# Halved staging loads, wider spacing of side work and stores, and one exponential over both heads of an attention step

## The edit

Each row load into `xst` becomes two loads of 1024 columns with a semaphore each; a half is loaded again once VectorE has read that half, and VectorE waits for halves. The list of side jobs is laid out anew: the next row's loads stand beside the last reads of this row. The delays of D3 to D7 and N1 to N6 grow by two or three ticks, and the stores of K and its differences (KS) come one tick later. In the first two groups, the differences of K (G) go alternately to VectorE and GpSimd; before, all were on VectorE. Where a step's scores are 512 or 384 wide and not of the odd masked kind, ScalarE takes both heads in one exponential, which waits for both scores and frees both halves of `s_ps` at its end.

```diff
     def difference(self):
...
         if cc == 3:
-            self.now(("KS", n))
+            self.at(1, "KS", n)
...
     def use(self, e):
...
         if kind == "x":
-            self.jobs += [("L1", e, 0), ("L1", e, 1), ("L2", e), None, ("L4", e, 0), ("L4", e, 1)]
-            if e >= 7:
-                self.jobs += [("X", e + 1), None, None, None]
+            after = e + 4 if e == 4 else e + 1
+            xs = [[("X", after, 0)], [("X", after, 1)]] if e == 4 or e >= 8 else [[], []]
+            self.jobs += [[("L1", e, 0)], [("L1", e, 1)], [("L2", e)], [], []]
+            self.jobs += [[("L4", e, 0)] + xs[0], [("L4", e, 1)] + xs[1]]
+            if e >= 8:
+                self.jobs += [[], [], []]
         elif kind == "w1":
-            self.jobs += [("W1", e, 0), ("W1", e, 1), ("X", e + 1), None, None, None]
+            self.jobs += [[("W1", e, 0), ("X", e + 1, 0)], [("W1", e, 1), ("X", e + 1, 1)], [], [], []]
         else:
-            self.jobs += [("W2", e, i) for i in range(4)] + [("WS", e)]
-            if e + 1 < len(XUSES):
-                self.jobs += [("X", e + 1), None, None]
+            xs = [[("X", e + 1, 0)], [("X", e + 1, 1)]] if e + 1 < len(XUSES) else [[], []]
+            self.jobs += [[("W2", e, 0)], [("W2", e, 1)] + xs[0], [("W2", e, 2)], [("W2", e, 3)] + xs[1] + [("WS", e)]]
+            self.jobs += [[], [], [], []]
...
-            self.at(3, "N1", u[1], u[2])
+            self.at(5, "N1", u[1], u[2])
         if kind == "O" and u[2] == 3:
-            for i, later in ((2, 4), (3, 6), (4, 7), (5, 9), (6, 10)):
+            for i, later in ((2, 6), (3, 8), (4, 9), (5, 11), (6, 12)):
...
-            for i, later in ((3, 4), (4, 4), (5, 8), (6, 12), (7, 12)) if a < NA - 1 else ((3, 1), (4, 1), (5, 2), (6, 4), (7, 4)):
+            for i, later in ((3, 7), (4, 7), (5, 10), (6, 14), (7, 14)) if a < NA - 1 else ((3, 1), (4, 1), (5, 2), (6, 4), (7, 4)):
...
-                    _inc(sp.dma_start(xst[s][:], src[128 * i:128 * (i + 1), :]), xld[s], 16)
+                    _inc(sp.dma_start(xst[s][:, 1024 * half:1024 * half + 1024],
+                                      src[128 * i:128 * (i + 1), 1024 * half:1024 * half + 1024]), xld[s][half], 16)
...
                 elif kind == "G":                       # GpSimd
                     n, q = e[1:]
-                    if UNITS[n][1] < 2:
+                    if UNITS[n][1] < 2 and x % 2 == 0:
                         continue
...
-                    elif q0 > 128:
+                    else:
                         a_.wait_ge(tS.sem, 2 * k + 2)
                         _inc(a_.activation(pt[:, k % NP, :, q0:512], s_ps[:, :, q0:512], AF.Exp), aE, 2)
-                    else:
-                        a_.wait_ge(tS.sem, 2 * k + 1)
-                        _inc(a_.activation(pt[:, k % NP, 0, q0:512], s_ps[:, 0, q0:512], AF.Exp), aE)
-                        a_.wait_ge(tS.sem, 2 * k + 2)
-                        _inc(a_.activation(pt[:, k % NP, 1, q0:512], s_ps[:, 1, q0:512], AF.Exp), aE)
...
                 elif kind == "G":                       # VectorE
                     n, q = e[1:]
-                    if UNITS[n][1] >= 2:
+                    x = kidx(n)
+                    if UNITS[n][1] >= 2 or x % 2:
                         continue
```

More of the change, by code:

```diff
@@ L230, in job @@
         if self.jobs:
-            e = self.jobs.pop(0)
-            if e:
+            for e in self.jobs.pop(0):
                 self.now(e)
@@ L378, in fill @@
                 e = XUSES.index(("x", 4 * u[1] + u[2]))
-                while ("L4", e, 1) in self.jobs:
+                while any(("L4", e, 1) in x for x in self.jobs):
                     self.job()
@@ L405, in build @@
         for e in range(4):
-            self.add("X", e)
+            self.add("X", e, 0)
+            self.add("X", e, 1)
         for e in range(5):
@@ L414, in build @@
                 self.add("L4", e - 1, 1)
-                self.add("X", e + 3)
+                self.add("X", e + 3, 0)
+                self.add("X", e + 3, 1)
         self.xe = 4
@@ L660, in build_nc @@
     sWF = [C(f"sWF{i}") for i in range(4)]
-    xld = [C(f"xld{i}") for i in range(4)]
+    xld = [[C(f"xld{i}a"), C(f"xld{i}b")] for i in range(4)]
     vL1 = C("vL1"); gL2 = C("gL2"); vL4 = C("vL4")
@@ L665, in build_nc @@
     evB = [C("evB0"), C("evB1")]
-    gG = C("gG")
+    gG = [C("gG0"), C("gG1")]
     sKS = [C("sKS0"), C("sKS1")]
@@ L709, in _ @@
                 if kind == "X":
-                    u = e[1]
+                    u, half = e[1:]
                     s = x_slot[u]
@@ L713, in _ @@
                         was, o = XUSES[u - 4 if u <= 8 else u - 1]
-                        sp.wait_ge({"x": vL4, "w1": vW1, "w2": vW2}[was].sem, o + 1)
+                        sp.wait_ge({"x": vL4, "w1": vW1, "w2": vW2}[was].sem, 2 * o + half + 1)
                     what, i = XUSES[u]
                     src = x_d if what == "x" else wf_d
-                    _inc(sp.dma_start(xst[s][:], src[128 * i:128 * (i + 1), :]), xld[s], 16)
-                    if u == 3:
+                    _inc(sp.dma_start(xst[s][:, 1024 * half:1024 * half + 1024],
+                                      src[128 * i:128 * (i + 1), 1024 * half:1024 * half + 1024]), xld[s][half], 16)
+                    if u == 3 and half == 1:
                         _inc(sp.dma_start(maskq[:], mask_d), sMask, 16)
@@ L728, in _ @@
                     s = kidx(n) % 2
-                    sp.wait_ge(gG.sem, kidx(n) + 1)
+                    sp.wait_ge(gG[s].sem, kidx(n) // 2 + 1)
                     _inc(sp.dma_start(d_k[pr][:, 512 * g:512 * (g + 1)], kbf[:, s, :]), sKS[s], 16)
@@ L748, in _ @@
                     i = XUSES[u][1]
-                    sp.wait_ge(vW2.sem, i + 1)
+                    sp.wait_ge(vW2.sem, 2 * i + 2)
                     _inc(sp.dma_start(d_wf[128 * i:128 * (i + 1), :], xh[:, h_use[u] % 4, :]), sWS, 16)
@@ L778, in _ @@
                             sp.wait_ge(evB[n % 2].sem, n // 2 + 1)
-                        sp.wait_ge(gG.sem, NPAIR * NGRP)
+                        for s in range(2):
+                            sp.wait_ge(gG[s].sem, NPAIR * NGRP // 2)
                         sp.wait_ge(sWS.sem, 16 * 16)
@@ L840, in _ @@
                     if t >= 4:
-                        g.wait_ge(vL4.sem, t - 3)
+                        g.wait_ge(vL4.sem, 2 * t - 6)
                     _inc(g.tensor_tensor(brs[:, t % 4:t % 4 + 1], bve[:, t % 4:t % 4 + 1], mhalf[:], ALU.pow), gL2)
@@ L844, in _ @@
                     n, q = e[1:]
-                    if UNITS[n][1] < 2:
+                    x = kidx(n)
+                    if UNITS[n][1] < 2 and x % 2 == 0:
                         continue
-                    x = kidx(n)
                     s = x % 2
@@ L851, in _ @@
                         if x == 2 * NPAIR:
-                            g.wait_ge(gG.sem, x)
+                            g.wait_ge(gG[0].sem, NPAIR)
                         g.wait_ge(evB[n % 2].sem, n // 2 + 1)
@@ L865, in _ @@
                     if q == 3:
-                        _inc(last, gG)
-                        g.wait_ge(gG.sem, x + 1)
+                        _inc(last, gG[s])
+                        g.wait_ge(gG[s].sem, x // 2 + 1)
                     else:
@@ L928, in unit @@
                     if lo == 0:
-                        t.wait_ge(vL4.sem, 4 * g + tt + 1)
+                        t.wait_ge(vL4.sem, 2 * (4 * g + tt) + 2)
                     e = XUSES.index(("x", 4 * g + tt))
@@ L1004, in unit @@
                 elif kind == "Z":
-                    t.wait_ge(vW1.sem, 17)
+                    t.wait_ge(vW1.sem, 33)
                     last = t.matmul(bank[:, 0:1], onesf[:], abs1[:], start=True, stop=True)
@@ L1161, in _ @@
                     if e[1] < NK:
-                        a_.wait_ge(vL4.sem, 8)
+                        a_.wait_ge(vL4.sem, 16)
                     _inc(a_.dma_start(kring[:, s, :], d_k[a % NPAIR][:, 512 * p:512 * (p + 1)]), sK[s], 16)
@@ L1211, in _ @@
                         if x >= 2:
-                            a_.wait_ge(gG.sem, x - 1)
+                            a_.wait_ge(gG[x % 2].sem, x // 2)
                         _inc(a_.activation(kst[:, x % 2, :], bank[:], AF.Copy), evB[n % 2])
@@ L1314, in _ @@
                     q = t % 4
[L1315 to L1318, removed]
+                    v.wait_ge(xld[s][e[2]].sem, 16 * (x_turn[e[1]] + 1))
+                    if e[2] == 0 and t >= 4:
+                        v.wait_ge(gL2.sem, t - 3)
                     for i in range(2 * e[2], 2 * e[2] + 2):
@@ L1340, in _ @@
                     lo = 1024 * e[2]
[L1341 to L1344, removed]
+                    _inc(v.tensor_scalar(xh[:, y % 4, lo:lo + 1024], xst[s][:, lo:lo + 1024], bmv[:, q, 0:1],
+                                         brs[:, q:q + 1], ALU.subtract, ALU.mult), vL4)
                 elif kind == "W1":
@@ L1348, in _ @@
                     half = e[2]
```

(17 more changed lines are left out.)

## The program it belongs to

```python
h = layernorm(x)                                  # no gain, no offset
Q, K, V = h @ W_Q, h @ W_K, h @ W_V               # 24 heads of 64, block-triangular weights
K, V = K + low_rank_K(h), V + low_rank_V(h)       # for the first 12 heads
attn = softmax(where(causal, Q @ K.T / 8, -1e30))
x = x + concat(attn @ V) @ W_O
w_q = clip(round(W / (mean(abs(W)) + 1e-5)), -1, 1)
out = x + layernorm(x) @ w_q.T + bias
```

## Where the time went without the edit

| | before |
|---|---|
| median of 2 runs | 3024.72 us (3002.15 to 3047.28) |
| profiled execution, its own time | 2902.03 us |
| its span | 2900.4 us (cores: 2879.6 to 2900.4 us) |
| granted TensorE clock, mean by core | 0.886 to 0.894 |
| PE busy | 2331.8 us, 80% |
| DVE busy | 1731.5 us, 60% |
| ACT busy | 1318.5 us, 45% |
| POOL busy | 619.2 us, 21% |
| DMA | 326.83 MB, mean 113 GB/s |

### One profiled run, no edit

How to read it: one execution, slowest core, us unless ns; L and a number is a source line. 1 busy time by engine, 2 the same in 40 slices (tenths; PEclk the granted TensorE clock), 3 DMA queues, 4 the chain that set the end, 5 groups by cost and what they waited for, 6 DMA issues and landing times.

```text
span 2900.4 us, 49960 instructions; the slowest of 8 cores (2879.6 to 2900.4 us)
## 1 busy us (share of the span) xinstructions
PE 2331.8 (80%) x11826; PEld 969.1 (33%) x11826; DVE 1731.5 (60%) x3278; ACT 1318.5 (45%) x2433; POOL 619.2 (21%) x1076
## 2 busy tenths in 40 slices
PE   3595888786787798889886777678898989898968
PEld 1253343342333334234332223222333333333323
DVE  5424665646665766767576776566676777675020
ACT  1021233333344454456453344445666676666532
POOL 2000142521221322122112111102211121211233
PEclk8798899987889899899897888868998999899989
DMA  9957375753442434233335544673433433333233
GB/s 207 165 65 138 88 155 115 143 129 84 126 104 74 110 98 89 83 104 83 75 100 137 142 139 112 122 233 88 99 117 92 121 92 123 93 118 70 96 92 87
DMA packets 270556, 326.83 MB, mean 113 GB/s; under 512 B 87168, under 2 KB 244048, under 8 KB 255952
## 3 DMA queue, kind: packets, MB, share of 16 engines
q1 hardware_dynamic: 146384, 187.40, 24.5%
q10 hardware_dynamic: 110592, 101.20, 14.2%
q0 software_dynamic: 13312, 35.03, 7.4%
HBM read 265.71 MB, written 75.89 MB: 118 GB/s over the span
## 4 chain that ended last, share of the span: by engine, by line
PE 48%; DMA 19%; DVE 11%; issue 9%; ACT 6%; POOL 5%; SPq 1%; ACTq 1%; another core or an unknown queue 1%; DVEq 0%; POOLq 0%
PE o_ps L1143 11%; PE s_ps L1050 9%; PE pb L1041 7%; DMA xst<-wft 6%; PE m_ps L1065 6%; PE pb L960 4%; PE pb L996 3%; PE pb L1019 3%; DVE mpart L1429 3%; DMA rb<-d_rd 2%; DMA xst<-x_seq 2%; DMA dsb<-ou 2%; POOL dbf L860 2%; POOL khat L863 2%; PE pb L977 2%
## 5 line engine op out<-in xcount | busy, mean ns | idle before, releaser
L1429 DVE TENSOR_REDUCE mpart<-m_ps 128x1 f32<-128x512 f32 (+1 forms) x1536 | 944.3, 651 | 376.6 <-PE m_ps L1065 371.3
L1065 PE MATMUL m_ps<-kring,qb 64*128 64x512 bf16 (+1 forms) x1728 | 570.2, 398 | 275.1 <-DVE mpart L1429 198.8
L1050 PE MATMUL s_ps<-qb,dring 64*128 64x512 bf16 (+3 forms) x1920 | 602.0, 374 | 11.1 <-ACT pt L1265 6.5
L1272 ACT ACTIVATE pt<-s_ps 128x512 bf16<-128x512 f32 (+1 forms) x672 | 396.4, 590 | 467.5 <-PE s_ps L1050 440.7
L1143 PE MATMUL o_ps<-pt,vring 128*65 128x512 bf16 (+3 forms) x1920 | 575.9, 384 | 34.2 <-POOL pt L876 28.3
L1274 ACT ACTIVATE pt<-s_ps 128x512 bf16<-128x512 f32 (+1 forms) x672 | 395.0, 588 | 140.7 <-PE s_ps L1050 137.6
L960 PE MATMUL pb<-xhat,wk_sb 128*128 128x512 bf16 x1056 | 303.9, 413 | 45.3 <-ACT kst L1213 19.9
L1041 PE MATMUL pb<-wf_sb,xnt 128*128 128x512 bf16 x1024 | 271.7, 394 | 23.3 <-ACT xnt L1249 23.3
L996 PE MATMUL pb<-wv_sb,xhat 128*128 128x512 bf16 (+1 forms) x1344 | 287.5, 347 | 3.1 <-ACT kst L1213 1.6
L907 POOL TENSOR_TENSOR x<-part,x 128x512 f32<-128x512 f32 x128 | 162.4, 1270 | 546.8 <-ACT part L1242 545.9
L1050 PEld LDWEIGHTS s_ps<-qb,dring 64*128 64x128 bf16 x1920 | 139.1, 95 | 407.1 <-issue 386.3
(11 more groups left out here) (95 smaller groups left out, 2061.0 us busy)
## 6 DMA issues: line engine op xcount, KB each, us to landing
xst<-x_seq SPq DMA_DIRECT2D x32, 1024.0 KB, 7.0
xst<-wft SPq DMA_DIRECT2D x32, 1024.0 KB, 8.2
vring<-d_v ACTq DMA_DIRECT2D x240, 130.0 KB, 2.6
kring<-d_k ACTq DMA_DIRECT2D x240, 128.0 KB, 2.7
dring<-d_dk ACTq DMA_DIRECT2D x240, 128.0 KB, 3.0
x<-x_seq SPq DMA_DIRECT2D x16, 1024.0 KB, 5.2
x<-fbias POOLq DMA_DIRECT2D x16, 1024.0 KB, 9.6
out_own<-x SPq DMA_DIRECT2D x16, 1024.0 KB, 4.2
```

What stands on the lines that cost most here:

```text
L1050: return t.matmul(s_ps[:, h, q0:512], dring[64 * h:64 * h + 64, x % ND, 128 * (c % 4):128 * (c % 4) + 128], qb[64 * h:64 * h + 64, a % NQ, ...
L1065: return t.matmul(m_ps[:, h, 0:width], qb[64 * h:64 * h + 64, a % NQ, 128 * s:128 * s + 128], kring[64 * h:64 * h + 64, x % NK, 0:width], ...
L1272: _inc(a_.activation(pt[:, k % NP, 0, q0:512], s_ps[:, 0, q0:512], AF.Exp), aE)
L1429: inst = v.tensor_reduce(mpart[:, 4 * h + s, p:p + 1], m_ps[:, h, 0:plain], AX.X, ALU.max)
```

## Measured

The kernel now needs 0.94% more time.

The changed kernel took 2942.36 us (median of 17 runs, 2936.09 to 3015.99) against 2926.63 us for the kernel before (16 runs). The ratio is 1.0094 with a 95% interval of 1.0071 to 1.0116: slower by about 1%, where 3% faster was forecast. The 3024.72 us given ahead of the prediction was the median of two runs, 3002.15 and 3047.28 us, as long as executions of the same kernel in which one die or both show a lower granted clock (3004.06 us with 0.84 to 0.86, 3033.39 us with 0.77 to 0.78 on one die); the ratio, and the times of the experiments, leave such runs out.

What follows compares the result with a forecast made beforehand. The prediction took TensorE, 80% busy, as the bound. From 3024.72 us it took 90 us for less waiting, with the exponential priced at zero and the G split at zero to 15 us: 2935 us, range 2815 to 3015.

Steps and rivals of the forecast that it cites:

- TensorE bounds the kernel, and VectorE's waits for loads hold it up: Whole kernel: TensorE is the bound, 80% busy; it waits 198.8 us for maxima from VectorE, itself held by loads.
- The better spaced transfers bring about 90 us: Loads and denominators: some 155 us less VectorE waiting, two thirds back on TensorE, 100 us, put at 90 us.
- the 155 us less waiting: VectorE's waits: nearly all of 48.0 us, half of 95.8 us, and 60 us for denominators should go.
- the longer delays of the denominators: Three more ticks before D3, one between D5 and D6: VectorE's 166 us of denominator waits falls by 60 us.
- Each load is half as large and so lands sooner: W1 and x rows into xst: one tick more lead and half-size loads take away half of 95.8 us.
- The single exponential starts after the second score and ends later, but TensorE has work meanwhile, so it is priced at zero: Attention steps: the exponential ends a few tenths later, but TensorE has PV, maxima and unit pieces; cost zero.
- The strongest way to the other side, 0.25 us on all 672 steps, 168 us: Attention steps: next scores wait for the whole exponential, costing 168 us, time 3100 us; chance of slower 0.08.
- The exponential saves 0.15 us a step: ScalarE, 45% busy: one exponential of 1024 elements takes about 1.03 us against 2 x 0.6 us.
- The G split brings zero to 15 us: First 300 us: splitting G relieves VectorE, gaining zero to 15 us.

## Looking back

### Why the prediction was wrong on one side of its sum and right on the other

The main cause of the measured outcome: the single exponential over both heads costs about 4 to 5% (alone in the kernel before: ratio 1.0423, interval 1.0356 to 1.0490), and this is slightly more than the 4% that the rest of the change brings (with one exponential per head put back, the changed kernel took 0.96 of the kernel before). The change is a gain and a loss of nearly equal size, 1.0094 together.

The forecast of 2935 us stands close to the measured 2942.36 us by luck. It was 3024.72 less 90 us; the base was 98 us above the 2926.63 us that the kernel before takes over 16 runs, and the change gained nothing.

- *TensorE bounds the kernel, and VectorE's waits for loads hold it up.* Right. VectorE's waits for xst went from 143.8 to 63.5 us. With the exponentials per head put back, which leaves all the rest of the change, they were 79.9 us, and TensorE's waits for the maxima 131.9 us where they had been 198.8.
- *The better spaced transfers bring about 90 us.* Right in kind, a little low. With the exponentials per head put back, two runs took 2818.7 and 2838.9 us where the kernel before took 2928.4 to 2949.5 us: some 110 us. Of the sources in the sum, one was wrong: 60 of the 155 us less waiting were put down to the longer delays of the denominators. It counted one more tick between the load of the reciprocals and VectorE's reading of them, which the edit does not give: they stand 8 and 12 ticks behind the task's end before, 10 and 14 after. With those delays set back the kernel took 2808.5 and 2810.5 us, not longer, though VectorE's waits for the denominators rose from 141.5 to 175.8 us. What is left, halved loads, their spacing, the later stores and the G split (differences of K in part on GpSimd), brings it all; those four were not taken apart.
- *Each load is half as large and so lands sooner.* Right, by the page's median times to landing: 5.8 us for 8.2 for the feed-forward weight, 6.5 for 7.0 for x. The DMA engines moved 113 GB/s on average before and 111 after, and up to 233 and 223 GB/s in one of the page's 40 slices, so the mean rate was not their ceiling. The Trainium skill, "DMA: Bandwidth & Descriptors", section "Bandwidth", gives the rule to batch DMAs to 1 MiB or more for 75% or more of peak bandwidth. The change goes below that size; what counted here was when a load starts and lands, not a rate near peak, so no run here tests the rule.
- *The single exponential starts after the second score and ends later, but TensorE has work meanwhile, so it is priced at zero.* This is the step that failed. It named TensorE's work by its kind and put no duration beside it. In a plain step of the last 12 of the 48 attention tasks (384 steps, the shortest) the work behind the second score (maximum, two products with V, three pieces of a unit) would have let the next score start about 1.46 us after it: the pieces start at 2374.64, three take 0.81 us and one 0.38, so one starts every 0.22 us, and a fourth matmul could start at about 2375.29, against 2373.83 for the second score (an estimate from these rows). The exponential's end was 0.47 + 1.02 = 1.49 us behind that score, the next score's start 0.14 us more. That is a tie, not a cover, and in a step already stretched. With the 0.23 us from first to second score that the kernel before shows, the loop would be 0.23 + 0.47 + 1.02 + 0.14 = 1.86 us (an estimate from rows of both kernels), over the median step before of 1.74 us. So TensorE has to stand at the wait for the exponential, and then comes the second part: three more waits stand between the first score and the maximum's matmul, 0.106 us apart in the trace, and the second score comes behind them. The gap from first to second score grew from 0.23 to 0.55 us; it lies in the loop too, and the median step locked at 2.19 us.
- *The strongest way to the other side, 0.25 us on all 672 steps, 168 us.* This named the mechanism, and its price was near: by the trace, all 48 tasks took 146 us longer with the single exponential alone (2403 to 2549 us), and 143 us longer in the changed kernel than with the exponentials put back (2302 to 2445 us), 0.21 to 0.22 us for each of the 672 steps. Of this, 86 and 92 us fell on the last 12 tasks. It was put as the way to "slower", at a chance of 0.08. Its mechanism is what happened, and only the gain of the rest kept the time near that of the kernel before.
- *The exponential saves 0.15 us a step.* Too much. Two of 0.59 us overlap: their pair took 1.09 us from the first start to the last end, and the single one 1.02 us, so it saves 0.07 us.
- *The G split brings zero to 15 us.* The first score of the attention tasks came at 301 us where it had been 308, and at 307 and 314 us in the two runs with exponentials per head; no gain shows beyond that scatter.

What was shown on each side: making only the start late (both exponentials wait for both scores) left the last 12 tasks at 787 us, making only the release late left them at 814 us, both together, as in the single exponential, 870 us; with neither, 778 us. With the single exponential kept and the two scores computed side by side (not run with one exponential per head) the first-to-second gap fell to 0.00 us, the median step to 1.86 us, and the time to 0.9686 of the kernel before (0.9664 to 0.9708), 4% under the changed kernel. So it is the loop through score, exponential and score that costs, and not, in the main, the exponential's length on ScalarE. The loop with its waits is read from the traces; no run took the three waits away by themselves, so their share of the loss stays open.

### What to carry to other kernels

Before two instructions that work on two halves of a double buffer are merged, write down the loop that the merge closes, producer, consumer, and back to the producer, and compare it with the short steps of the kernel, not with the engine's average load: here 1.86 us by the gaps of the kernel before, which became 2.19 us, against a median step of 1.74 us. Every wait that stands between the two producers belongs to the loop. If the merge is wanted, put the two producers side by side first. And judge two halves of a change apart: a gain of 4% stood behind a result of 1% slower.

### What the runs showed of the hardware

TensorE's busy time hid the loss: from 1950 to 2700 us it stood at 680.6 us before and 676.9 us after, while the weight loads fell from 3314 to 2997, and the page's share rose from 80% to 83%. A matmul of 512 columns shows 0.37 to 0.38 us when it stands alone, but three in a row show 0.81 us together, so they start 0.22 us apart, and a start that comes up to 0.15 us late leaves no gap in the busy time. The Trainium skill, "Perfetto Trace Analysis", says in its opening note that matmul busy time "is a bad metric, because matmuls are pipelined"; by that note this trace agrees. Of the two measures that the note offers instead, the useful share of peak flops was not worked out here; the busy time of the weight loads did not show the loss either: 253.4 to 259.7 us, up. Their count did.

The wait itself was hidden too. The row of TensorE's scores waiting for the exponential had 44.4 us, the loss was over 100 us. No one row has the rest. Idle time before the scores' weight loads, under "issue", rose from 386.3 to 450.7 us; the maxima's weight loads had such gaps 656 times and not 386 (0.25 us in the step shown); and TensorE's busy time rose from 2331.8 to 2435.9 us for the same 11826 weight loads.

A wait that is already fulfilled is not free behind one that is not: three of them, each a record of its own, took 0.106 us apiece on TensorE. Where TensorE did not have to stand (no wait between score and maximum, 1433 of 1936 steps before), the two weight loads came 0.00 us apart.

The granted clock gives no part of the loss: it was 0.909 to 0.916 in the profiled execution after and 0.886 to 0.894 before, so the slower kernel had the faster clock.
